# A post-norm decoder layer with routed experts on one core: how GpSimd paces the row scatters

## The edit

Each scatter is now a call of its own (`scatter(n)`, tile n // 2, choice n % 2) and has a wait of its own on a product of TensorE. In stage b, groups 5, 6 and 7 issue eight each. In the shared expert's stage four are issued for each group, two on up products and two on down products, for which `sh_down_mm` now signals each of its four parts. The last eight of the 64 go behind the returning scatters of the expert tiles 0, 2, ... 14, whose first 16 are unrolled on GpSimd. DVE's `base(6)` and `base(7)` leave the places behind tiles 3 and 5 and come together behind tile 23.

```diff
+IN_LOOP = 56
-        def scatter(g):
-            pool.wait_ge(s["slot_ok"], g // 2 + 1)
-            pool.wait_ge(s["tk_ok"], 16 * (g + 1))
-            for t in range(g * GT, g * GT + GT):
-                if g + 5 < NG:
-                    pool.wait_ge(s["c_ok"], t + 5 * GT + 1)
-                elif g < NG - 4:
-                    pool.wait_ge(s["sh_ok"], min(2 * (t % GT) + 1, FC))
-                else:
-                    pool.wait_ge(s["sh_ok"], FC + 3 * (t - (NG - 4) * GT) // 2)
-                for k, rows in enumerate((tkr, tk1)):
-                    pool.indirect_dma_start(slots, bass.IndirectOffsetOnAxis(ap=slot[:, k, t:t + 1], axis=0),
-                                            rows[:, t, :], None).then_inc(scat[g // 2], 16)
+        def scatter(n):
+            t, k = n // 2, n % 2
+            g = t // GT
+            if n % (2 * GT) == 0:
+                pool.wait_ge(s["slot_ok"], g // 2 + 1)
+                pool.wait_ge(s["tk_ok"], 16 * (g + 1))
+            pool.indirect_dma_start(slots, bass.IndirectOffsetOnAxis(ap=slot[:, k, t:t + 1], axis=0),
+                                    (tkr, tk1)[k][:, t, :], None).then_inc(scat[g // 2], 16)
+
+        def in_group(g):
+            first = 2 * GT * (g - 5)
+            pool.wait_ge(s["dd_ps"], GT * g + 1)
+            scatter(first)
+            pool.wait_ge(s["dd_ps"], GT * g + 2)
+            scatter(first + 1)
...
+        def in_shared(g):
+            first = 2 * GT * 3 + 2 + 4 * (g - 1)
+            pool.wait_ge(s["shu_ps"], FC * g + 2)
+            scatter(first)
+            pool.wait_ge(s["shu_ps"], FC * g + FC)
+            scatter(first + 1)
+            pool.wait_ge(s["shk_ps"], 3 * (g - 1) + 2)
+            scatter(first + 2)
+            pool.wait_ge(s["shd_ps"], g)
+            scatter(first + 3)
...
         for g in range(1, NG + 1):
             weighted(g - 1)
-            if g >= 5:
-                scatter(g - 5)
-        for g in range(NG - 4, NG):
-            scatter(g)
+            if 5 <= g < NG:
+                in_group(g)
+        pool.wait_ge(s["x2T_ps"], NG - 1)
+        scatter(2 * GT * 3)
+        pool.wait_ge(s["lg_ps"], NG - 1)
+        scatter(2 * GT * 3 + 1)
+        for g in range(1, NG):
+            in_shared(g)
+        pool.wait_ge(s["shk_ps"], 3 * (NG - 1) + 2)
+        scatter(IN_LOOP - 2)
+        pool.wait_ge(s["shd_ps"], NG)
+        scatter(IN_LOOP - 1)
...
-        with pool.Fori(0, SLOT_TILES // NX) as i:
+        for t in range(2 * NX):
+            rows_out(t, t % NX)
+            if t % 2 == 0 and IN_LOOP + t // 2 < 2 * NT:
+                scatter(IN_LOOP + t // 2)
+        with pool.Fori(2, SLOT_TILES // NX) as i:
...
-            m.then_inc(s["shd_ps"], 1)
+                m.then_inc(s["shk_ps"] if k < GT - 1 else s["shd_ps"], 1)
...
             step(t, t, 0)
-            if t in (3, 5):
-                base(NG - 2 + (t - 3) // 2)
-        with dve.Fori(1, SLOT_TILES // NX) as i:
+        with dve.Fori(1, EARLY // NX) as i:
+            for n in range(NX):
+                step(i * NX + n, n, i)
+        base(NG - 2)
+        base(NG - 1)
+        with dve.Fori(EARLY // NX, SLOT_TILES // NX) as i:
             for n in range(NX):
                 step(i * NX + n, n, i)
```

More of the change, by code:

```diff
@@ L244, in decoder_layer @@
     tk_ok x2e_ok shift_ok rsteps hotb_ok rank_ps rk_ok slot_ok cnt_ok toff_ok st_pad iota_ok
-    pre_ok shu_ps sh_ok shd_ps base_ok xr_ps xrT_ok up_ps wst_ok hT_ok y_ps y_ok passed_pool
+    pre_ok shu_ps sh_ok shd_ps shk_ps base_ok xr_ps xrT_ok up_ps wst_ok hT_ok y_ps y_ok passed_pool
     passed_dve passed_act passed_pe mv2_ok lnv2_ok rstd2_ok fina_ok find_ok tot_ps st_fin st_out""".split()
@@ new lines, in in_group @@
+        def in_group(g):
[4 more added lines that the diff above has]
+            scatter(first + 1)
+            pool.wait_ge(s["dd_ps"], GT * g + 3)
+            scatter(first + 2)
+            pool.wait_ge(s["u_ps"], GT * g + 1)
+            scatter(first + 3)
+            pool.wait_ge(s["dd_ps"], GT * g + 4)
+            scatter(first + 4)
+            pool.wait_ge(s["u_ps"], GT * g + 2)
+            scatter(first + 5)
+            pool.wait_ge(s["lg_ps"], g - 1)
+            scatter(first + 6)
+            pool.wait_ge(s["u_ps"], GT * g + 4)
+            scatter(first + 7)
```

## What the kernel has to compute

```python
def _L0_ffn_ref(x, shared_up, shared_down, routed_up, routed_down, router_w):
    def _expert(x, w_up, w_down):
        h = jax.nn.gelu(jnp.einsum('bsh,hf->bsf', x, w_up), approximate=False)
        return jnp.einsum('bsf,fh->bsh', h, w_down)
    shared_out = _expert(x, shared_up[0], shared_down[0])              # (128 -> 512 -> 128)
    probs = jax.nn.softmax(jnp.einsum('bsh,he->bse', x, router_w), axis=-1)
    top_k_prob, top_k_idx = jax.lax.top_k(probs, 2)                    # 2 of 8 experts
    gates = jnp.einsum('bsk,bske->bse', top_k_prob, jax.nn.one_hot(top_k_idx, 8))
    routed_out = sum(gates[..., e:e + 1] * _expert(x, routed_up[e], routed_down[e]) for e in range(8))
    return shared_out + routed_out + x
# x, ctx: (64, 64, 128) float32
x = _layernorm(x + _L0_attn_ref(x, ...))           # self-attention, 8 heads, relative bias
x = _layernorm(x + _L0_xattn_ref(x, ctx, ctx, ...)) # mLSTM in its parallel form, 4 heads
x = _layernorm(x + _L0_ffn_ref(x, ...))
```

## The kernel as it stood

| what | before |
|---|---|
| median of three runs | 537.6 us |
| the profiled execution's own time | 536.77 us |
| its span | 534.8 us |
| PE / DVE / ACT / POOL busy | 93% / 59% / 51% / 33% |
| mean granted clock of TensorE | 0.924 |
| scatters of stage b | 228.31 to 278.8, in runs of 2 to 6 |
| next scatters, back to back | 16 from 287.65 to 307.9; 8 from 314.49 to 324.5 |
| last scatters, back to back | 12 from 329.52 to 344.6; 4 from 347.54 to 352.9 |
| first routed matmul of an expert tile | 361.95 |

### One profiled run, no edit

One profiled execution on the slowest core, in us unless ns is written; L12 is line 12 of the kernel. 1 busy time (PEld: TensorE's weight loads), 2 busy tenths in 40 slices (PEclk: granted clock), 3 DMA queues, 4 the chain that ended last, 5 costly groups with the idle time before them and its releaser, 6 DMA issues.

```text
span 534.8 us, 15308 instructions
## 1 busy us (share of the span) xinstructions
PE 497.1 (93%) x5212; PEld 396.7 (74%) x5213; DVE 313.6 (59%) x1002; ACT 274.6 (51%) x623; POOL 178.2 (33%) x194
## 2 busy tenths in 40 slices
PE   8899999999889999999999679699999999999984
PEld 6577777777765566665469469599999999999731
DVE  5478777877884578857638134245444445445236
ACT  5576766676677888666418074023232233233226
POOL 5511101110000110153454745533554555555400
PEclk9899999999989999775659859889999999999999
DMA  4399500000000251111011201231222222222086
GB/s 129 101 224 205 151 2 2 2 1 4 22 3 21 62 177 42 40 56 41 27 59 41 74 26 35 67 75 37 71 66 65 64 69 68 64 66 70 36 268 204
DMA packets 47878, 37.97 MB, mean 71 GB/s; under 512 B 5456, under 2 KB 41184, under 8 KB 47824
## 3 DMA queue, kind: packets, MB, share of 16 engines
q1 hardware_dynamic: 43072, 28.10, 20.7%
q0 software_dynamic: 4320, 8.92, 4.7%
q10 hardware_dynamic: 432, 0.20, 0.1%
HBM read 19.30 MB, written 16.34 MB: 67 GB/s over the span
## 4 chain that ended last, share of the span: by engine, by line
PE 78%; DVE 8%; issue 6%; DMA 3%; ACT 2%; POOL 2%; SPq 0%; DVEq 0%; POOLq 0%; ACTq 0%
PE bank L1199 12%; PE bank L1189 12%; PE bank L1146 7%; PE bank L1032 4%; PE bank L1052 4%; PE bank L1036 4%; PE bank L834 3%; PE bank L887 3%; PE bank L836 2%; PE bank L835 2%; PE bank L877 2%; PE pair L857 2%; DMA wdn<-routed 2%; PE pair L967 2%; PE bank L979 2%
## 5 line engine op out<-in xcount | busy, mean ns | idle before, releaser
L474 POOL DMA_INDIRECT routed<-zbuf x71 | 74.3, 1046 | 79.1 <-DVE zbuf L1652 50.2
L779 ACT ACTIVATE prob<-bank 128x512 f32<-128x512 f32 x71 | 42.4, 598 | 105.2 <-PE bank L1189 103.3
L1199 PE MATMUL bank<-wdn,prob 128*128 x568 | 78.0, 280 | 0.2 <-issue 0.2
L1189 PE MATMUL bank<-cT,prob 128*128 128x128 f32 x568 | 76.3, 277 | 1.2 <-DVE cT L1639 0.5
L1189 PEld LDWEIGHTS bank<-cT,prob 128*128 128x128 f32 x568 | 68.9, 191 | 3.2 <-issue 2.3
L1199 PEld LDWEIGHTS bank<-wdn,prob 128*128 128x128 f32 x568 | 68.9, 191 | 1.2 <-issue 0.4
L1646 DVE COPY prob<-wup 128x512 f32 x71 | 30.4, 428 | 45.5 <-issue 23.3
L1146 PE MATMUL bank<-sdn,qblk 128*128 128x128 f32 x256 | 37.7, 300 | 11.2 <-issue 11.2
L459 POOL DMA_INDIRECT slots<-tkr,slot x32 | 32.1, 1002 | 40.2 <-DVE cmat L1410 14.7
L1146 PEld LDWEIGHTS bank<-sdn,qblk 128*128 128x128 f32 x256 | 34.6, 212 | 14.4 <-issue 13.9
L1652 DVE TENSOR_SCALAR zbuf<-bank,zbuf 128x128 f32<-128x128 f32 x71 | 24.9, 351 | 28.6 <-PE bank L1199 16.3
(11 more groups left out here) (284 smaller groups left out, 1035.0 us busy)
## 6 DMA issues: line engine op xcount, KB each, us to landing
slots<-x2T SPq DMA_DIRECT2D x8, 585.0 KB, 11.5
zbuf<-slots SPq DMA_DIRECT2D x71, 65.0 KB
tkr<-in_x SPq DMA_DIRECT2D x8, 256.0 KB, 3.1
cs<-in_ctx SPq DMA_DIRECT2D x8, 256.0 KB, 2.8
wup<-in_L_ffn_routed_up SPq DMA_DIRECT2D x1, 2048.0 KB, 9.4
zbuf<-tkr SPq DMA_DIRECT2D x8, 256.0 KB
wup<-routed SPq DMA_DIRECT2D x8, 256.0 KB, 3.6
wdn<-routed SPq DMA_DIRECT2D x8, 256.0 KB, 4.4
```

The lines of the kernel that those rows point to most:

```text
L474: pool.indirect_dma_start(routed, bass.IndirectOffsetOnAxis(ap=xr[n][:, :].bitcast(I32)[:, DEST:DEST + 1], axis=0), yr[n % 4][:, :], None) ...
L779: act.activation(hT[:, n % 2, :], bank[2 + n % 2][:, :], ACT.Gelu).then_inc(s["hT_ok"], 1)
L1189: m = mm(bank[2 + n % 2][:, c * P:(c + 1) * P], wst[:, n % 2, c * P:(c + 1) * P], xrT[:, n % 2, :], start=True, stop=True)
L1199: m = mm(bank[6 + n % 2][:, 0:D], hT[:, n % 2, c * P:(c + 1) * P], wdn[:, bass.ds(e * (FC * D) + c * D, D)], start=(c == 0), stop=(c == FC ...
```

## On the chip

New time over old: 0.964, so faster.

The kernel after takes 519.8 us (median of four runs, 516.65 to 526.56) where the kernel before takes 539.4 us (median of four, 537.56 to 541.47). The ratio is 0.964, with a 95% interval of 0.956 to 0.972. The profiled execution took 516.65 us, its span is 514.8 us, and the mean granted clock of TensorE is 0.976 (before: 0.924). Some executions of one kernel run at a lower granted clock and take up to 4% longer; they are in the medians and left out of the ratios.

What follows compares the result with a forecast made beforehand. PE was taken to bound the kernel from about 228 to 390 us. The sum was 537.6 - 20 (bursts) + 5 (3 small stalls, 1.5 expert tiles, 0.5 bases) = 522.6, said as 522 us; 515 to 533 in 8 cases of 10.

Steps and rivals of the forecast that it cites:

- The stalls in the down products: Shared expert's down products: PE stands still without a shown wait during back-to-back scatters; about 20 us hang on these bursts.
- small ones: Shared expert's stage: small PE stalls expected to stay after the scatters are spaced, about 3 us.
- That GpSimd pauses when PE stalls, and so limits the stalls: Shared stage: each spaced scatter waits for a PE product, so GpSimd pauses with PE; small stalls stay, about 3 us.
- Late instructions as the cause: Shared stage: PE's instructions reach it late while GpSimd issues scatters about 0.3 us apart; evidence from timing alone.
- the first stall: Shared stage, 298 to 312 us: PE ran 32 matmuls in 14 us where 4.6 us are needed, 9.4 us lost.
- the second stall: Shared stage, 339.6 to 351.4 us: little more than one down product takes 11.8 us, about 8 us lost.
- Stage b: a term that was missing: The affected stretch was given as about 228 to 390 us, PE-bound; the sum has no separate term for stage b.
- The expert tiles: First 16 expert tiles: 24 scatters, 31 us, against 30 us of tiles; GpSimd just full, giving back perhaps 1.5 us.
- the two base sums: Two bases in a row on DVE, expected to give back another 0.5 us.
- The rival of 545 us: First expert tiles: full GpSimd starves PE, 24 scatters cost 28 us, time about 545 us; any slower result given 0.07.

## Review

### Why the prediction's number was right although two of its steps missed

The prediction was 522 us, range 515 to 533, from 537.6 us before; measured were 519.8 us, a ratio of 0.964 (0.956 to 0.972). The main cause of the gain is that GpSimd's indirect scatters run at other times beside the work of TensorE, which bounds the kernel there. It has two parts, which the runs separate: in the shared expert's stage the wider spacing ends TensorE's stalls (11.2 us of pauses became 0.0), worth 9.4 us, and in the mLSTM stage (stage b) the new waits keep its clock up (0.91 and not 0.63), worth about 9 us. The two traces span 534.8 and 514.8 us, and cut at the same instructions they differ like this: 12.4 us less in stage b, 18.3 us less in the shared expert's stage, 7.0 us more in the first sixteen expert tiles, 1.9 us more in the others, and 1.8 us more in what lies outside (2.6 us of that ahead of any scatter, where the code is the same).

**The stalls in the down products: right, and of the right size.** The prediction took about 20 us off for two stalls of PE that no wait explains, 8 and 9.4 us and their half clock, and gave back 3 us for small ones: 17 us net. The shared stage went from 86.7 to 68.4 us. PE's pauses under "issue" inside the down products were 11.2 us and are 0.0. The rest of the 18.3 us is busy time, 63.2 us in place of 73.5 us, at a clock of 0.95 in place of 0.82. That the scatters cause the stalls is shown by three runs. With the scatters of this stage alone back on their old waits, in rows 0.3 us apart, one stall returned (5.8 us of pauses, 77.8 us for the stage). With the same old waits and a small GpSimd write between the scatters, which widened the gap to 0.50 us, the pauses were 0.6 us and the stage 70.8 us. With only stage b's waits changed, the pauses were 11.2 us as before. So it is the closeness, and not a wait on a product of TensorE, that matters for these 32 scatters. It is not the whole rule, though: the same gap of 0.50 us behind the last forty scatters of the kernel before left 4.4 us of pauses in the down products and one of 3.6 us ahead of an up product, and won only 4.4 us of the stage. Those pauses came from the tenth scatter on, so the number in a row does not explain the difference; it stays open.

**That GpSimd pauses when PE stalls, and so limits the stalls: not needed.** The prediction leaned on this for its 3 us. The run with the old waits and the wider gap had no such wait and was only 2.4 us behind in that stage.

**Late instructions as the cause: not shown, and one form of it does not fit.** The prediction read the pauses as TensorE's instructions coming late. The blocks of instructions that it loads from memory are in the trace, 37 packets of 16 KB for the whole kernel on the page (0.61 MB). In the trace before, one begins at 284.6 us and takes 1.0 us, 13 us before the first stall, and the next only at 316.9 us; in the trace after, the two blocks come at the same places in TensorE's instruction stream. The block ahead of the second stall was in by 337.4 us, and the first pause came at 340.1 us. By the Trainium skill, page "Runtime: NRT & Kernel Launch", section "Instruction fetch mechanics", an engine loads its instructions in 16 KiB blocks by a DMA queue of its own, the next while the current one runs; the packet size in this trace agrees. By these times the load of a block was not what PE waited for. What close scatters hold up inside the chip stays open.

**Stage b: a term that was missing.** The prediction gave the stretch from 228 us on as part of what the change touches and then put nothing in the sum for it. Between the two traces it is worth 12.4 us. The trace before had the sign of it: PE was busy almost throughout, 51.1 of 52.3 us, but at a clock of 0.63, that is, for a large part of the stretch at 1.2 and not 2.4 GHz. A stretch that is 98% busy can still be 24% shorter; the busy digits say nothing of this and the clock column says all of it. That the waits decide most of it is shown by both ways of asking. Put alone into the kernel before, the new waits gave 41.3 us there and 530.3 us in all, a ratio of 0.988 (0.979 to 0.997). With the old waits put back there alone, the kernel after took 48.6 us in the stretch in place of 39.9 us. Over all kernels traced, stage b took 39.5 to 42.0 us in the five with the new waits (39.9 in the kernel after), at a clock of 0.86 to 0.91, and 48.6, 50.5 and 52.3 us in the three with the old ones, at 0.63 to 0.76.

So the waits are worth about 9 us, and the other 3 to 4 us of the 12.4 us are luck of the execution that was traced: in the kernel before the clock had already fallen at the start of the stretch, 5.3 us ahead of the first scatter, where PE took 5.3 us for 32 matmuls; in the kernel after 34 matmuls at the same place took 3.1 us at a clock of 1.00, and in none of the other six traces had the clock fallen there. Through which event the old order makes TensorE drop to half clock is not settled: its idle time in the stretch was only 1.2 us before, and that first fall shows that the clock can go without a scatter. Nor is it shown that closeness is what matters here. The new waits still leave rows of two to four scatters 0.3 us apart where there were rows of two to six, and no run changed the gap in this stage.

**The expert tiles: right in sign, a quarter of the size.** The prediction said that GpSimd would be just full with 24 scatters in 16 tiles, giving back 1.5 us, and 0.5 us for the two base sums that DVE now makes in a row. (It counted 16 matmuls to a tile; the trace has 17, and the sixteen tiles took 31.1 us before and not 30.) The first sixteen tiles took 38.1 us and not 31.1 us, 7.0 us more. GpSimd was not full: it was busy for 20.5 of the 38.1 us and waited up to 2 us at a time for a result of DVE. What happened instead is in the timeline of the kernel after (start, duration, engine, line, what, and in brackets the idle time before it and its releaser):

```profile
338.18 0.96 POOL L508 DMA_INDIRECT routed<-zbuf  x1 [3.56 <-DVE zbuf L1690]
...
339.44 0.96 POOL L455 DMA_INDIRECT slots<-tkr,slot  x1 [0.30 <-DVE zbuf L1690]
...
339.92 1.07 PE L1237 MATMUL bank<-wdn,prob 128*128 x8
...
340.71 0.96 POOL L508 DMA_INDIRECT routed<-zbuf  x1 [0.30 <-issue]
...
342.54 0.35 DVE L1690 TENSOR_SCALAR zbuf<-bank,zbuf 128x128 f32<-128x128 f32 x1 [2.14 <-remote]
...
344.12 1.13 PE L1227 MATMUL bank<-cT,prob 128*128 128x128 f32 x8 [1.13 <-DVE prob L1684]
```

The third tile's down product (started at 339.92) ends at 340.99 and DVE, with nothing else to wait for in one of the first four tiles, takes it up only at 342.54, while three indirect scatters stand in a row on GpSimd. The late DVE then holds PE for 1.13 us. Why DVE is late is not shown; that it happens beside three close scatters is. Such pauses of PE come eight times in the first 46 us of the tiles, 8.0 us together. The scatters have this price in another place too: with the last eight issued in one row ahead of the tiles, PE had two pauses of 4.9 and 2.3 us there, the sixteen tiles took 41.8 us, the later ones 2.4 us less, and the whole kernel 520.9 us (517.1 to 525.3), no different from the change as it is. The two base sums cost nothing that can be seen: DVE runs both in 1.28 us at 388.55, and PE has no pause over 0.25 us near them; of the 1.9 us more in the later tiles, 1.7 us are the last two of those eight pauses.

**Moving the last eight is about even.** Two kernels with the new waits of stage b and the old ones of the shared stage tell it. With all 64 scatters ahead of the tiles, the shared stage and the first sixteen tiles took 86.4 and 31.1 us; with the last eight moved into the tiles (and the base sums behind tile 23), 77.8 and 38.5 us. The second stall goes, worth 8.6 us, and 7.4 us come back. The gain of the whole change is what stage b gives, about 9 us of its 12.4 us by the waits, and the wider spacing in the shared stage, 9.4 us (77.8 to 68.4).

That the number came out is in good part luck. The sum took off 15 us and the traces differ by 20.0 us: stage b's missing 12.4 us and 1.3 us more in the shared stage stand against 6.9 us more lost in the tiles than the 2 us allowed, and 1.8 us outside. The rival of 545 us, a starved TensorE among the first tiles, did happen in kind, at 8.0 us and not at 28 us.

### What to carry to other kernels

Read the granted clock of the stretch beside its busy share before saying what a change can win there: "98% busy" at a clock of 0.63 hides a quarter of the time. Where indirect DMAs from GpSimd must run beside dense small matmuls, look at the distance from the end of one to the start of the next and at how many follow each other; here sixteen in a row 0.3 us apart stopped TensorE from the ninth or tenth on, and eight ahead of the expert tiles from the third on. At 0.50 us apart, 32 of them did nearly nothing in one kernel, while forty in another still cost over 8 us of pauses. A scatter moved out of such a row is not free where it lands: price it there too, here at about 1 us of TensorE for each of eight (8.0 us of pauses).

### What the runs showed of the hardware that was not expected

Close indirect scatters slow more than one engine. In the trace before, during the second stall (339.4 to 346.5 us), SyncE's register instructions, most of them 0.01 to 0.3 us long elsewhere, took 0.70 us again and again (695, 708, 698, 700 and 697 ns; in this trace none outside the stall took over 0.5 us), and TensorE went on with a few matmuls between pauses of 0.24 to 1.15 us.

The stall outlasts the scatters. GpSimd's last one of the first row ended at 307.9 us, and PE's last pause at 310.6 us. The end of a scatter's row on GpSimd is not the end of its work, as the kernel after shows for one in the shared stage, first its instruction:

```profile
318.97 0.96 POOL L455 DMA_INDIRECT slots<-zbuf,slot  x1 [0.41 <-issue]
```

and then two pieces of the chain that ended last:

```profile
318.97 2.24 DMA slots<-zbuf,slot
321.21 0.52 DVEq L1588
```

GpSimd's instruction ran from 318.97 for 0.96 us, and its rows had landed 1.28 us after its end. The Trainium skill, page "Perfetto Trace Analysis", section "DMA Instruction — SWDGE (GPSIMD)", says that the profiler's end of such an instruction is when the descriptors are written and not when the data have moved; the trace agrees, with those 1.28 us.
